# Context in its final layout over a second load queue, feed-forward weights in halves of the chunks, finer query steps and new orders, in a gated cross-attention and mixture-of-experts kernel

## The chip, the cores and the metric

The kernel runs on all 8 cores of one Trainium2 chip. Each core computes 4 of the 32 batches, with no traffic between cores. The metric is the device time in microseconds of the slowest core. The engines are called PE (TensorE, with PEld for its weight loads), DVE (VectorE), ACT (ScalarE), POOL (GpSimd) and SP (SyncE, which here only issues DMAs).

## The reference, cut to what matters

```python
# x (32, 256, 256), ctx_512 (32, 77, 128), 16 heads of 16, 8 experts of 128, top 2
q, k, v = layernorm(x) @ Wq + bq, ctx @ Wk + bk, ctx @ Wv + bv
attn = softmax(q_heads @ k_heads.T / 4)                    # per head, 256 x 77
x = x + tanh(g_xattn) * ((attn @ v_heads) @ Wo + bo)
h = layernorm(x)
coef = top-2 mask of softmax(h @ router) * softmax(h @ router)
routed = sum_e coef[:, e] * ((silu(h @ gate[e]) * (h @ up[e])) @ down[e])
shared = (silu(h @ shared_gate) * (h @ shared_up)) @ shared_down
x = x + tanh(g_ffn) * (routed + shared)
```

## The kernel before

Each engine has a list of steps, written out by hand, which it runs in that order; semaphores join the lists. A step is a small function, such as `scores(b, s)` for batch b and step s, and most names exist on several engines (`gate_up` on PE, `gate_tanh` on ACT, `gate` on DVE or POOL).

**Opening.** SP issues all loads, one after another: x of batch 0, the constants (identity, key mask), the context `cin` with its 77 keys on the partitions, `wk`, `small` (biases and gates), `wq`, `wv`, x of batch 1, `wo`, `wr`, then pieces of the feed-forward weights. `turn_ctx` turns the context on the PE (L297), ACT copies it to `cT` (L493), `keys` (L315) and `values` (L325) multiply it for all four batches at once. `keys_hi` and `keys_lo` split the keys in two parts (ACT, DVE), `keys_spread` (POOL, L895) writes them block-diagonally into `kbd`. `values_out` (ACT, L498) copies the values to `vn`; then SP's `spread_values` copies them in 12 small DMAs (L219) into `vbd`, whose zeroes POOL wrote at the start.

**Attention of a batch.** `norm_stats`, `inv_std1` (POOL), `norm`, `turn_x`, `x_out`, `queries` (L306), `queries_hi` on ACT and `queries_lo` on DVE in two halves of two instructions each. Then eight `scores` (L336) of one accumulation each, with `maxima` on DVE (L680) and `exps` on ACT (L528); only two PSUM banks hold scores, so `scores(s)` waits for `exps(s-2)`. `turn_p` (L355) turns the probabilities in three parts (c = 0, 1, 2), `probs_out` copies them, `attend` (L368) multiplies them by `vbd`. `normalise`, `turn_o`, `attended_out`, `out_proj` (L387), `residual`.

**Feed-forward network of a batch.** `norm2_stats`, `inv_std2` (POOL, L868 and L870), `norm2` (L730), `turn_x2`, `x2_hi`, `x2_lo`, `route` (L413, L415), `top2`, `coefs`, `turn_coefs`, a trip of the coefficients through DRAM and back to every partition (SP, L244 and L251). Ten chunks (two shared, eight experts): `gate_up` (12 matmuls of 256 columns, L434), `gate_tanh`, `gate`, `hidden`, `weighted` (POOL, L912, experts only), `hidden_hi` (ACT, L581), `hidden_lo` (POOL, L917), `down` (6 matmuls, L456). `add_up` and a store end the batch.

**Weights.** Gate, up and down weights lie in DRAM whole. They come in six pieces of 640 KB into `ffn_whole`, which has room for five; `weights_hi` (ACT, L591) writes the rounded part, `weights_lo` the rest, piece 0 on DVE (L802), pieces 1 to 5 on POOL (L922). A gate or up piece is one half of the contraction over all ten chunks, so `gate_up(0, 0)` needs four pieces. The first chunks' tanh and gate tiles and the coefficient rows lie in the same room as `ffn_whole`, so they wait until it is free.

The PE's list puts the attention of batch b + 1 between the chunks of batch b. Its start up to the first chunk:

```python
turn_ctx(); keys(); turn_x(0); values(0); queries(0); bias_through_wo(); values(1); scores(0, 0) ...
turn_p(1, 0, 2); attend(1, 0); turn_x2(0); turn_p(1, 1, 0); scores(1, 6)
scores(1, 7); gate_up(0, 0); gate_up(0, 1); route(0); gate_up(0, 2); gate_up(0, 3); turn_p(1, 1, 1)
```

## Time and profile before

| | |
|---|---|
| median of 3 runs | 184.54 us (184.04 to 184.69) |
| the profiled execution | 184.35 us, of which the span of its slowest core is 181.9 us |
| busy share of the span | PE 90%, PEld 84%, POOL 60%, DVE 57%, ACT 52% |
| spans of the 8 cores | 179.7 to 181.9 us |
| loads of the opening, KB and us from issue to landing | x 256, 3.1 (median of four); constants 70, 2.5; context 154; wk 256, 5.0; small 133, 6.0; wq 256, 5.9; wv 128, 6.0 |
| weight pieces | 640 KB each, six, 9.7 to 12.4 us from issue to landing |

The profile is one execution, read on its slowest core, core 5, unless another is named. A row of a timeline gives the start and the time that the merged instructions cover; in brackets stands the idle time ahead of them with what ended it. "PEclk" is the clock that the PE was granted, as a share of 2.4 GHz; 0.50 is its other level, 1.2 GHz.

### The profile page before, as it was taken

The numbers are of one execution on the slowest core, as the hardware profiler recorded it, in microseconds if no ns is written. First come the engines' busy times: TensorE is split into PE (matmuls) and PEld (weight loads), VectorE is DVE, ScalarE is ACT, GpSimd is POOL, SyncE is SP. The second block draws the span as 40 slices with busy tenths as digits, with TensorE's granted clock in tenths as the row PEclk, the third lists the DMA queues.
The fourth block names the chain that finished last, engine by engine and source line by source line (L and its number), as shares of the span: only waits on it lengthen the run. The fifth ranks groups of instructions, "written<-read, shape, count | busy, mean of one in ns | idle before, by whom it ended". The sixth has DMA issues, their size and how long they took to land.

```text
span 181.9 us, 3582 instructions; the slowest of 8 cores (179.7 to 181.9 us)
## 1 busy us (share of the span) xinstructions
PE 163.0 (90%) x1200; PEld 152.8 (84%) x1200; DVE 104.5 (57%) x308; ACT 93.7 (52%) x282; POOL 108.3 (60%) x127
## 2 busy tenths in 40 slices
PE   0499669788789999999999999999999999999992
PEld 0377458677679999999999989999999999999982
DVE  2056996764878738855464695684425665344421
ACT  2145997857463236986334358765333544334330
POOL 8365098999884227878720367551337664467670
PEclk9999786999999999999999999999999999999999
DMA  4899413600000060000000411006001000241001
GB/s 83 248 306 342 156 33 93 196 4 0 0 4 0 2 231 4 2 4 4 0 0 5 173 58 58 4 4 227 9 0 57 4 0 0 68 182 43 0 0 58
DMA packets 5755, 12.09 MB, mean 66 GB/s; under 512 B 688, under 2 KB 4075, under 8 KB 5227
## 3 DMA queue, kind: packets, MB, share of 16 engines
q1 hardware_dynamic: 5739, 11.88, 20.0%
q8 instruction: 9, 0.15, 0.3%
q14 instruction: 7, 0.06, 0.1%
...
## 4 chain that ended last, share of the span: by engine, by line
PE 61%; DVE 5%; issue 2%; POOL 2%; ACT 1%; DVEq 0%; POOLq 0%; ACTq 0%
PE ps_gu L434 28%; PE ps_d L456 13%; PE ps_c L368 6%; PE ps_s L336 2%; PE ps_a L306 2%; PE ps_c L387 2%; PE ps_b L355 2%; DVE qs L672 2%; PE ps_c L355 1%; PE ps_a L399 1%; PE ps_a L415 1%; POOL h L917 1%; PE ps_a L413 1%; POOL ffn_whole L912 1%; PE ps_b L377 1%
## 5 line engine op out<-in xcount | busy, mean ns | idle before, releaser
L917 POOL TENSOR_TENSOR h<-ffn_whole,h 128x256 fp32r<-128x256 f32 x40 | 29.1, 735 | 23.4 <-ACT h L581 23.1
L434 PE MATMUL ps_gu<-x2T,wg 128*128 128x256 f32 x240 | 36.6, 288 | 0.8 <-issue 0.7
L528 ACT ACTIVATE pr<-ps_s,mx 128x77 f32<-128x77 f32 x128 | 30.1, 341 | 10.3 <-DVE mx L680 10.3
L434 PE MATMUL ps_gu<-x2T,wu 128*128 128x256 f32 x240 | 35.3, 282 | 0.0
L456 PE MATMUL ps_d<-wd,h 128*128 128x256 f32 x240 | 34.0, 286 | 0.5 <-POOL h L917 0.4
L434 PEld LDWEIGHTS ps_gu<-x2T,wg 128*128 128x128 f32 x240 | 31.7, 188 | 1.4 <-issue 1.0
L434 PEld LDWEIGHTS ps_gu<-x2T,wu 128*128 128x128 f32 x240 | 31.6, 188 | 0.0
L456 PEld LDWEIGHTS ps_d<-wd,h 128*128 128x128 f32 x240 | 30.5, 189 | 1.2 <-ACT h L581 0.8
L912 POOL TENSOR_TENSOR ffn_whole<-ffn_whole 128x256 f32<-128x256 f32 x32 | 23.4, 736 | 11.8 <-DVE ffn_whole L791 6.7
L566 ACT ACTIVATE ffn_whole<-ps_gu 128x256 f32<-128x256 f32 x31 | 12.2, 395 | 27.8 <-PE ps_gu L434 27.8
L791 DVE TENSOR_TENSOR ffn_whole<-ps_gu,ffn_whole 128x256 f32<-128x256 f32 x40 | 16.8, 423 | 12.8 <-POOL ffn_whole L904 7.1
L783 DVE SCALAR_TENSOR_TENSOR ffn_whole<-ffn_whole,ps_gu 128x256 f32<-128x256 f32 x31 | 13.0, 418 | 18.4 <-ACT ffn_whole L566 18.4
L581 ACT CAST h<-ffn_whole 128x256 fp32r<-128x256 f32 x40 | 16.5, 415 | 13.7 <-PE ps_d L456 9.2
L895 POOL TENSOR_TENSOR kbd<-kt,consts 128x616 fp32r<-128x616 f32 x16 | 19.3, 1224 | 6.5 <-DVE kt L663 4.6
L368 PE MATMUL ps_c<-vbd,pT 128*128 128x136 f32 (+1 forms) x160 | 20.1, 279 | 0.9 <-DVE pT L690 0.9
L368 PEld LDWEIGHTS ps_c<-vbd,pT 128*128 128x128 f32 (+1 forms) x160 | 19.2, 188 | 1.4 <-DVE pT L690 1.4
L680 DVE TENSOR_REDUCE mx<-ps_s 128x4 f32<-128x308 f32 x32 | 14.4, 472 | 8.6 <-PE ps_s L336 8.4
L336 PE MATMUL ps_s<-kbd,qs 128*128 128x308 f32 x64 | 15.9, 351 | 3.0 <-ACT pr L528 2.5
L336 PEld LDWEIGHTS ps_s<-kbd,qs 128*128 128x128 f32 x64 | 10.7, 208 | 4.7 <-issue 2.6
L904 POOL TENSOR_TENSOR ffn_whole<-ffn_whole 128x256 f32<-128x256 f32 x9 | 6.6, 733 | 12.2 <-ACT ffn_whole L571 12.2
L306 PE MATMUL ps_a<-xT,wq 128*128 128x256 f32 x32 | 9.2, 437 | 1.2 <-DVE xT L659 1.2
L672 DVE SCALAR_TENSOR_TENSOR qs<-ps_a,small,qs 64x256 fp32r<-64x256 f32 x16 | 7.0, 480 | 4.3 <-ACT qs L517 4.2
...
## 6 DMA issues: line engine op xcount, KB each, us to landing
...
ffn_whole<-in_wu SPq DMA_DIRECT2D x2, 640.0 KB, 12.4
...
```

The costliest lines, as they stand in the source:

```text
L336: last = mm(ps_s[:, s % 2, 0:HALF], qs[:, g, t * P:(t + 1) * P], kbd[:, n, g], start=(n == 0), stop=(n == 1))
L368: last = mm(ps_c[:, m * VW:(m + 1) * VW], pT[0:rows, t, at], vbd[0:rows, i, :, m, b], start=(i == 0), stop=(i == NB - 1))
L434: last = mm(ps_gu[:, n_ch % 2, at:at + S], w2[:, w, k, m * P:(m + 1) * P], x2T[:, b % 2, a, k], start=(n == 0), stop=(n == 3 * KD - 1))
L456: last = mm(ps_d[:, t * D:(t + 1) * D], h2[:, n_ch % HBUF, a, t * P:(t + 1) * P], wd[:, w, m], start=(m == 0 and n == 0 and t == 0), stop= ...
L528: last = nc.scalar.activation(pr[:, t, m, at:at + LK], ps_s[:, s % 2, j * LK:(j + 1) * LK], ACT.Exp, bias=mx[:, s, j:j + 1])
L581: nc.scalar.copy(h2[:, n_ch % HBUF, 0], hf[:, n_ch % HBUF]).then_inc(f_hhi, 1)
L680: V.tensor_reduce(mx[:, s], ps_s[:, s % 2, 0:HALF].rearrange("p (j k) -> p j k", j=HPS), AX.X, ALU.max, negate=True).then_inc(a_mx, 1)
L783: V.scalar_tensor_tensor(sg[:, c], th[:, c], 1.0, ps_gu[:, c, 0:S], ALU.add, ALU.mult).then_inc(f_sg_dve, 1)
L791: V.tensor_tensor(hf[:, n_ch % HBUF], ps_gu[:, c, S:2 * S], sg[:, c], ALU.mult).then_inc(f_h, 1)
L895: G.tensor_tensor(kbd[:, :, g].rearrange("p n (j k) -> p n j k", j=HG), kt[:, b, :, g].unsqueeze(2).broadcast_to([P, 2, HG, LK]), key_mask ...
L912: G.tensor_tensor(v, v, coef_rows[:, b % 2, m - NSH], ALU.mult).then_inc(f_hc, 1)
L917: G.tensor_tensor(h2[:, n_ch % HBUF, 1], hf[:, n_ch % HBUF], f32(h2[:, n_ch % HBUF, 0]), ALU.subtract).then_inc(f_hlo, 1)
```

## The change

- The host gives the context turned (128 rows of 4 x 77), and it lands straight in `cT`; `cin`, `turn_ctx` and the copy to `cT` are gone. Context and `wk` are issued by ACT, ahead of its first step.
- `small` is gone: its narrow columns are part of the constants, and the output bias is a load of its own into `bo_gained`.
- `queries_hi` and `queries_lo` run in four quarters of one instruction, each with its own count; `scores` waits for its quarter. The third and fourth `queries_hi` wait for an earlier `queries_lo`.
- `ffn_whole` has room for all six pieces. A gate or up piece is now five chunks over the whole contraction, in the order gate, up, down of chunks 0 to 4, then of chunks 5 to 9. `gate_up(0, 0)` waits for pieces 0 and 1, `down(0, 0)` for piece 2, `gate_up(0, 5)` for 3 and 4, `down(0, 5)` for 5. SP issues pieces 0 to 2 ahead of `spread_values`, pieces 3 to 5 behind it and behind x of batches 2 and 3.
- `hf` is a buffer of its own; the coefficient rows lie in the room of pieces 0, 1 and 3, 4, and their DMAs wait for these pieces only.
- All four lists are in a new order.

```diff
-N_WHOLE = 5
+N_WHOLE = 6
...
+        room = ffn_whole[:].rearrange("p n w -> p (n w)")
+        coef_rows = [room[:, n * 3 * FW:n * 3 * FW + E * S].rearrange("p (e s) -> p e s", e=E) for n in range(2)]
...
+        chunk_room = room[:, E * S:3 * FW]
...
+        hf = sb("hf", [P, HBUF, S])
...
+        for h in range(2):
+            at = slice(h * half * P, (h + 1) * half * P)
+            ffn_pieces += [(w_in[:, :, at], w[:, 0, :, at], w[:, 1, :, at]) for w_in, w in ((wg_in, wg), (wu_in, wu))]
...
             sp.dma_start(consts[:], consts_in).then_inc(l_consts, 16)
-            sp.dma_start(cin[:], ctx_in.rearrange("b k d -> k b d")).then_inc(l_c, 16)
-            sp.dma_start(wk[:].rearrange("p g c -> p (g c)"), wk_in).then_inc(l_wk, 16)
-            sp.dma_start(small[:], small_in).then_inc(l_small, 16)
             sp.dma_start(wq[:], wq_in).then_inc(l_wq, 16)
             sp.dma_start(wv[:], wv_in).then_inc(l_wv, 16)
+            sp.dma_start(bo_gained[:], bo_in).then_inc(l_bo, 16)
...
-                if n == N_WHOLE:
+                if n == 3:
                     spread_values()
                     for b in range(2, B):
                         load_batch(b)
-                    sp.wait_ge(w_flo_dve, 1)
...
+            def ctx_in_place():
+                act.dma_start(cT[:].rearrange("p b k -> p (b k)"), ctx_in).then_inc(l_c, 16)
+                act.dma_start(wk[:].rearrange("p g c -> p (g c)"), wk_in).then_inc(l_wk, 16)
...
-                    pe.wait_ge(a_qlo, 2 * b + g % 2 + 1)
+                    pe.wait_ge(a_qlo, QG * b + g + 1)
...
-                        pe.wait_ge(w_flo_pool, 2 * KD - len(DVE_PIECES))
+                        pe.wait_ge(w_flo_pool, 1)
...
+                if n_ch == half:
+                    pe.wait_ge(w_flo_pool, 4)
...
+                if g > 1:
+                    act.wait_ge(a_qlo, QG * b + g - 1)
...
-                    act.wait_ge(w_flo_pool, len(ffn_pieces) - len(DVE_PIECES))
+                    act.wait_ge(w_flo_pool, 2)
```

The start of the new lists, as far as the first chunks:

```python
# PE
keys(); values(0); turn_x(0); values(1); queries(0)
bias_through_wo(); scores(0, 0); scores(0, 1); scores(0, 2); scores(0, 3); turn_p(0, 0, 0)
scores(0, 4); turn_x(1); scores(0, 5); turn_p(0, 0, 1); turn_p(0, 0, 2); queries(1); scores(0, 6)
scores(0, 7); attend(0, 0); scores(1, 0); turn_p(0, 1, 0); scores(1, 1); turn_p(0, 1, 1)
turn_p(0, 1, 2); scores(1, 2); attend(0, 1); scores(1, 3); scores(1, 4); turn_o(0); out_proj(0)
scores(1, 5); turn_p(1, 0, 0); scores(1, 6); turn_p(1, 0, 1); turn_p(1, 0, 2); scores(1, 7)
attend(1, 0); turn_x2(0); turn_p(1, 1, 0); turn_p(1, 1, 1); turn_p(1, 1, 2); route(0); gate_up(0, 0)
# ACT
ctx_in_place(); keys_hi(0); keys_hi(1); values_out(0); keys_hi(2); keys_hi(3); queries_hi(0, 0)
queries_hi(0, 1); values_out(1); queries_hi(0, 2); queries_hi(0, 3); exps(0, 0); exps(0, 1) ...
queries_hi(1, 3); weights_hi(0); exps(1, 1); exps(1, 2); weights_hi(1); attended_out(0); exps(1, 3)
exps(1, 4); probs_out(1, 0); exps(1, 5); exps(1, 6); exps(1, 7); weights_hi(2); x2_hi(0)
probs_out(1, 1); route_exp(0); gate_tanh(0, 0); weights_hi(3); weights_hi(4); coefs_out(0)
# DVE
invariants(); norm_stats(0); norm(0); ones(); keys_lo(0); x_out(0); keys_lo(1); bv_spread() ...
probs_out(0, 1, 1); probs_out(0, 1, 2); maxima(1, 1); queries_lo(1, 3); maxima(1, 2); wr_lo()
weights_lo(0); normalise(0, 1); norm_stats(2); maxima(1, 3); maxima(1, 4); residual(0); maxima(1, 5)
maxima(1, 6); probs_out(1, 0, 1); probs_out(1, 0, 2); norm2_stats(0); maxima(1, 7); norm2(0)
# POOL
inv_std1(1); keys_spread(1, 0); keys_spread(1, 1); keys_spread(1, 2); keys_spread(1, 3); biased(0)
keys_spread(2, 0); inv_std1(2); biased(1); weights_lo(1); inv_std2(0); weights_lo(2)
keys_spread(2, 1); keys_spread(2, 2); keys_spread(2, 3); weights_lo(3); inv_std1(3); hidden_lo(0, 0)
weights_lo(4); gate(0, 3); weighted(0, 2); weighted(0, 3); hidden_lo(0, 1); hidden_lo(0, 2)
```

## Rows read from the trace of the kernel before

**Rows 1.** The page, part 1: busy us, share of the span, instructions.

```profile
PE 163.0 (90%) x1200; PEld 152.8 (84%) x1200; DVE 104.5 (57%) x308; ACT 93.7 (52%) x282; POOL 108.3 (60%) x127
```

**Rows 2.** Spans and granted TensorE clock of three of the eight cores.

```profile
core 2: 181.9 us, clock 0.972
core 3: 179.7 us, clock 0.987
...
core 5: 181.9 us, clock 0.979
```

**Rows 3.** Timeline: first gate and up matmuls on core 5, then on core 3.

```profile
52.20 0.95 PE L434 MATMUL ps_gu<-x2T,wg 128*128 128x256 f32 x6 [0.74 <-issue]
...
50.30 0.95 PE L434 MATMUL ps_gu<-x2T,wg 128*128 128x256 f32 x6 [0.73 <-issue]
```

**Rows 4.** Windows, core 5: busy per engine, PEclk, DMA share, GB/s.

```profile
52.20:176.80 124.60, 123.90 (x998) 121.48 (x998) 71.39 (x225) 62.15 (x196) 68.90 (x96) 1.00 0.12 42
```

**Rows 5.** Timeline of the opening, core 5: start us, us, engine, line, operation.

```profile
1.73 0.50 SPq L225 DMA_DIRECT2D cin<-in_ctx  x1
2.27 0.42 SPq L226 DMA_DIRECT2D wk<-in_wk  x1
...
6.64 0.77 PE L297 MATMUL ps_c<-consts,cin 77*128 77x77 f32 x4 [6.64 <-DMA cin<-in_ctx]
...
7.92 2.42 PE L315 MATMUL ps_s<-cT,wk 128*128 128x308 f32 x4 [0.51 <-ACT cT L493]
...
19.25 0.59 ACT L498 COPY vn<-ps_c 77x512 f32<-77x512 f32 x1
```

**Rows 6.** Windows of the opening, core 5: last columns are DMA share and GB/s.

```profile
2.50:3.00 0.50, 0.00 (x0) 0.00 (x0) 0.00 (x0) 0.00 (x0) 0.50 (x1) 1.00 1.04 363
...
4.00:4.50 0.50, 0.00 (x0) 0.00 (x0) 0.46 (x5) 0.00 (x0) 0.50 (x1) 1.00 0.41 38
```

**Rows 7.** Timeline: the value copies on core 5, then on core 3.

```profile
19.86 9.46 SPq L219 DMA_DIRECT2D vbd<-vn  x12
...
18.65 9.46 SPq L219 DMA_DIRECT2D vbd<-vn  x12
...
29.58 2.56 PE L368 MATMUL ps_c<-vbd,pT 128*128 128x136 f32 x20 [0.39 <-DMA vbd<-vn]
```

**Rows 8.** Groups by line: count, busy us, mean ns, idle before.

```profile
L895 POOL TENSOR_TENSOR kbd<-kt,consts 128x616 fp32r<-128x616 f32 x16 | 19.3, 1224 | 6.5 <-DVE kt L663 4.6 <-PE ps_s L336 1.9
L922 POOL TENSOR_TENSOR wg<-ffn_whole,wg 128x1280 fp32r<-128x1280 f32 x1 | 2.9, 2919 | 6.1 <-ACT wg L591 6.1
L591 ACT CAST wg<-ffn_whole 128x1280 fp32r<-128x1280 f32 x2 | 2.6, 1276 | 0.0
L802 DVE TENSOR_TENSOR wg<-ffn_whole,wg 128x1280 fp32r<-128x1280 f32 x1 | 1.5, 1494 | 0.0
```

**Rows 9.** Chain that ended last, pieces: start us, us, what.

```profile
55.31 0.11 PE ps_a L415
...
56.09 2.99 PE ps_gu L434 x24
...
59.08 0.44 PE ps_c L355 x4
59.52 0.22 PE ps_b L355 x2
...
66.04 1.74 PE ps_a L306 x8
```

**Rows 10.** Windows: clock low on core 2 and on core 3; queries, core 5.

```profile
21.70:31.60 9.90, 8.88 (x28) 7.13 (x29) 6.88 (x12) 7.65 (x22) 8.31 (x6) 0.50 0.32 83
...
21.50:24.70 3.20, 3.20 (x12) 2.52 (x13) 3.09 (x3) 3.20 (x11) 3.14 (x2) 0.50 0.13 34
...
27.18 3.48 PE L306 MATMUL ps_a<-xT,wq 128*128 128x256 f32 x8 [1.16 <-DVE xT L659]
```

**Rows 11.** Timeline, core 5: the second normalisation beside a POOL instruction.

```profile
48.14 1.61 DVE L730 TENSOR_SCALAR x2h<-x,mv,rstd 128x256 f32<-128x256 f32 x2 [0.60 <-POOL rstd L870]
```

More of the change, by code:

```diff
@@ L466, in _ @@
-            turn_p(1, 0, 1); turn_p(1, 0, 2); attend(1, 0); turn_x2(0); turn_p(1, 1, 0); scores(1, 6)
-            scores(1, 7); gate_up(0, 0); gate_up(0, 1); route(0); gate_up(0, 2); gate_up(0, 3); turn_p(1, 1, 1)
-            turn_p(1, 1, 2); turn_coefs(0); down(0, 0); turn_x(2); down(0, 1); attend(1, 1); gate_up(0, 4)
-            turn_o(1); queries(2); out_proj(1); gate_up(0, 5); down(0, 2); scores(2, 0); scores(2, 1)
-            gate_up(0, 6); down(0, 3); scores(2, 2); turn_x2(1); scores(2, 3); turn_p(2, 0, 0); down(0, 4)
@@ L471, in _ @@
-            gate_up(0, 7); scores(2, 4); gate_up(0, 8); scores(2, 5); turn_p(2, 0, 1); scores(2, 6)
-            turn_p(2, 0, 2); gate_up(0, 9); attend(2, 0); turn_p(2, 1, 0); scores(2, 7); down(0, 5); down(0, 6)
-            down(0, 7); route(1); turn_p(2, 1, 1); turn_p(2, 1, 2); down(0, 8); gate_up(1, 0); gate_up(1, 1)
-            attend(2, 1); gate_up(1, 2); turn_o(2); turn_coefs(1); gate_up(1, 3); turn_x(3); out_proj(2)
-            queries(3); gate_up(1, 4); down(0, 9); scores(3, 0); gate_up(1, 5); gate_up(1, 6); turn_x2(2)
@@ new lines, in _ @@
+            attend(1, 1); turn_coefs(0); gate_up(0, 1); turn_o(1); turn_x(2); gate_up(0, 2); queries(2)
+            gate_up(0, 3); scores(2, 0); down(0, 0); gate_up(0, 4); scores(2, 1); out_proj(1); scores(2, 2)
+            gate_up(0, 5); scores(2, 3); down(0, 1); turn_p(2, 0, 0); down(0, 2); gate_up(0, 6); scores(2, 4)
+            turn_p(2, 0, 1); turn_p(2, 0, 2); scores(2, 5); turn_x2(1); down(0, 3); scores(2, 6); gate_up(0, 7)
+            route(1); scores(2, 7); turn_p(2, 1, 0); down(0, 4); attend(2, 0); turn_coefs(1); gate_up(0, 8)
@@ new lines, in _ @@
+            gate_up(0, 9); down(0, 5); turn_x(3); gate_up(1, 0); queries(3); turn_p(2, 1, 1); turn_p(2, 1, 2)
+            down(0, 6); scores(3, 0); scores(3, 1); gate_up(1, 1); down(0, 7); gate_up(1, 2); scores(3, 2)
+            down(0, 8); down(0, 9); scores(3, 3); attend(2, 1); scores(3, 4); scores(3, 5); gate_up(1, 3)
+            turn_o(2); gate_up(1, 4); turn_p(3, 0, 0); scores(3, 6); out_proj(2); down(1, 0); scores(3, 7)
+            down(1, 1); turn_p(3, 0, 1); turn_p(3, 0, 2); gate_up(1, 5); gate_up(1, 6); down(1, 2); down(1, 3)
@@ L840, in _ @@
-            x_out(2); hidden(0, 2); hidden(0, 3); norm(3); normalise(1, 1); gate(0, 4); hidden(0, 4)
-            queries_lo(2, 0); queries_lo(2, 1); residual(1); norm2_stats(1); maxima(2, 0); maxima(2, 1)
-            gate(0, 5); hidden(0, 5); norm2(1); maxima(2, 2); maxima(2, 3); hidden(0, 6); x2_lo(1); maxima(2, 4)
-            gate(0, 7); hidden(0, 7); maxima(2, 5); probs_out(2, 0, 1); probs_out(2, 0, 2); maxima(2, 6)
-            gate(0, 8); hidden(0, 8); hidden(0, 9); normalise(2, 0); maxima(2, 7); top2(1); coefs(1)
@@ L845, in _ @@
-            probs_out(2, 1, 1); probs_out(2, 1, 2); gate(1, 0); hidden(1, 0); gate(1, 1); hidden(1, 1)
-            normalise(2, 1); gate(1, 2); hidden(1, 2); x_out(3); hidden(1, 3); residual(2); norm2_stats(2)
-            queries_lo(3, 0); queries_lo(3, 1); gate(1, 4); maxima(3, 0); hidden(1, 4); norm2(2); add_up(0)
-            gate(1, 5); hidden(1, 5); maxima(3, 1); maxima(3, 2); hidden(1, 6); x2_lo(2); gate(1, 7); hidden(1, 7)
-            maxima(3, 3); maxima(3, 4); top2(2); coefs(2); gate(1, 8); hidden(1, 8); probs_out(3, 0, 1)
@@ L855, in _ @@
[L855 to L857 removed]
+            invariants(); norm_stats(0); norm(0); ones(); keys_lo(0); x_out(0); keys_lo(1); bv_spread()
+            keys_lo(2); norm_stats(1); queries_lo(0, 0); keys_lo(3); queries_lo(0, 1); maxima(0, 0)
+            queries_lo(0, 2); maxima(0, 1); queries_lo(0, 3); maxima(0, 2); maxima(0, 3); norm(1); maxima(0, 4)
@@ new lines, in _ @@
+            normalise(1, 0); x2_lo(0); probs_out(1, 1, 1); probs_out(1, 1, 2); top2(0); norm(2); coefs(0)
+            normalise(1, 1); gate(0, 0); hidden(0, 0); x_out(2); gate(0, 1); norm_stats(3); hidden(0, 1)
+            gate(0, 2); hidden(0, 2); queries_lo(2, 0); queries_lo(2, 1); maxima(2, 0); queries_lo(2, 2)
+            hidden(0, 3); maxima(2, 1); gate(0, 4); queries_lo(2, 3); residual(1); hidden(0, 4); norm2_stats(1)
+            maxima(2, 2); gate(0, 5); maxima(2, 3); hidden(0, 5); norm2(1); maxima(2, 4); probs_out(2, 0, 1)
```

258 lines of the change are left out of this document (116 added, 142 removed).

## The prediction, made before the changed kernel ran

> **What bounds the kernel now.** The page first: the PE is busy for 163.0 of 181.9 us [rows 1], so a gain has to come out of the remaining stretches, or out of PE work that is taken away. The spans of the cores come next: they run from 179.7 to 181.9 us, and the slow ones have the lower mean clock [rows 2]. Then the timeline at one landmark, the first matmul of the feed-forward network (gate_up(0,0), L434). It starts at 52.20 us on core 5 and at 50.30 us on core 3 [rows 3]; taken off the spans, 129.7 and 129.4 us remain. Cores 0, 1, 2, 4, 6 and 7 give the same remainder within 129.4 to 130.2. The windows say why it is so constant: from 52.2 to 176.8 us the PE is busy for 123.90 of 124.60 us at the full 2.4 GHz (PEclk 1.00) [rows 4]. So behind the landmark the PE's work sets the time; ahead of it, chains between engines do. The end is, by a sum that can be used below: start of gate_up(0,0) + 129.4 us, less what PE work has been moved ahead of it. In the tail six down steps, add_up(3) and a store stand in the same order before and after the change.
>
> Ahead of the landmark I read the timeline in three pieces.
> (a) The opening. The context is issued third on SP at 1.73 us, wk fourth at 2.27; turn_ctx starts at 6.64, and the keys' first matmul at 7.92 [rows 5].
> (b) The values. values_out(1) starts at 19.25 and takes 0.59 [rows 5]; SP then issues twelve small copies into vbd, one after the other, for 9.46 us [rows 7]. On core 3 they run from 18.65 to 28.11, and attend(0,0) at 29.58 is marked as waiting for them [rows 7], 1.5 us past the last issue. On core 5 something else is late as well: queries(1) takes 3.48 us [rows 10] for what takes 1.74 at full clock [rows 9].
> (c) From attend(0,0) to gate_up(0,0): 50.30 − 29.58 = 20.7 us on core 3. It is a chain through DVE, ACT, PE and POOL.
>
> **The change part by part.**
> *Removed PE work.* turn_ctx is 0.77 us and its copy on ACT fills the time up to 7.92: 7.92 − 6.64 = 1.28 us ahead of the keys [rows 5]. The context now lands in its final layout.
> *Context and wk on ACT's queue.* Both are issued about 1 us earlier than wk is now. No row shows a load issued by ACT. From below: x of batch 0 (256 KB), context (154), constants (78) and wk (256) are 744 KB; the opening's fast window moves 363 GB/s, while the one at 4.0 us moves 38 GB/s with the engines 0.41 busy, and that is when the context in its 77-row layout moves [rows 6]. At some 300 KB/us from 2.5 us on, keys could start at about 5.0. From above: 7.92 less 1.0 of earlier issue gives 6.9, which is also what a table load of ACT ahead of the issues would give. wk's own 5.0 us to landing (the page's part 6) from an issue at 1.2 gives 6.2. I take 5.8: the middle, since the slow window falls away. That is 2.1 us earlier. The Trainium skill (DMA: Bandwidth & Descriptors, Why a DMA increments its semaphore by 16 and not by 1) says that a transfer is split over the largest number of engines up to 16 that divides its leading dimension: 11 for 77 rows, 16 for 128. By that rule the trace agrees: engines half idle at 4.0 us.
> *From the keys to the values.* The PE's order is keys (4.27), values(0) 0.83, turn_x(0) 0.48, values(1) 0.83, queries(0) 1.8, with x_out's 0.7 hidden beside values(1). Its end is 5.8 + 8.4 = 14.2. ACT then does two quarter-queries (0.42 each) and values_out(1) (0.59): 15.7. Before, it was 19.84 on core 5, with a weights_hi of 1.28 [rows 8] in front of it; that one moves back. In this stretch keys_lo(1) now stands behind x_out(0) on DVE and so waits for turn_x(0), until about 11.5; keys_spread(0,1) to (0,3) on POOL, 1.22 each [rows 8], follow it and end at 16.7, before scores(0,3) ask for them at 18. Cost nothing; with 1.5 us less cover it would show in exps.
> *The value copies.* Twelve issues, 9.46 us, unchanged and at 15.7 at the head of SP's queue (eleven loads are issued by 7 us): 25.2, and 1.5 to land: attend(0,0) at 26.6. By my walk the scores and exps of batch 0 would let it go at 24.5, because two weights_hi and weights_lo(0) have left ACT and DVE there. So a PE wait of about 2 us for vbd comes in, on every core; the gain up to here is 29.58 − 26.6 = 3.0 us against core 3. Behind these copies SP holds x of batches 2 and 3 and three weight pieces, which land by some 35 us; norm_stats(2) wants its x at 35.5. Nothing.
> *From attend(0,0) to gate_up(0,0).* ACT now has three weights_hi here instead of one (+2.55 us), DVE weights_lo(0) (1.49) [rows 8], while two exps steps of batch 0 (1.85) fall ahead. My walk: attend ends 28.9; DVE is then busy without a gap until 35.7 (normalise, maxima, probs_out, queries_lo, weights_lo(0), normalise(0,1)); turn_o, attended_out, out_proj, residual to 39.6; two maxima, two probs_out, norm2_stats to 42.7; inv_std2 and norm2 to 44.4; turn_x2, weights_hi(2) in front of x2_hi (0.4 us of real waiting), x2_hi, x2_lo, route: 47.6. That is 21.0 us, against 20.7 before. norm2 met a POOL instruction before and took 1.61 us for what takes 1.2 or less elsewhere [rows 11]; POOL is free at that point now, and the 0.4 are in the walk.
> *What lies ahead of the landmark now.* turn_p(1,1,1) and (1,1,2), 0.66, and route(0), 56.09 − 55.31 = 0.78 [rows 9], came after it: 1.44 us of PE work less behind it, 128.0.
> *Weights by halves.* Each piece costs the same: 1.28 on ACT, 2.92 on POOL or 1.49 on DVE [rows 8]. gate_up(0,0) needs pieces 0 and 1 (ready at 41.9), down(0,0) piece 2, gate_up(0,5) pieces 3 and 4. Three or four of the five POOL pieces now fall behind 45 us. POOL has there 2.9 + three keys_spread 3.7 + 2.9 + two small ones and 2.9: piece 4 is ready at 59.2. The PE reaches gate_up(0,5) after 15.7 us of work: 63.3. Cover 4.1 us, cost nothing. hidden_lo(0,0) is ready at 56.3, down(0,0) comes at 58.8. The coefficients' broadcast lands near 60 and POOL asks for it then.
> *Quarter-queries, constants joined, the bias load apart, hf a buffer of its own, no wait for ffn_whole.* Same instructions, finer waits. scores(b,0) can start one or two quarters earlier (under 0.9 us), all ahead of the vbd wait or inside the saturated stretch. Nothing beyond what the walk holds.
>
> **The sum.** 5.8 (keys) + 9.9 + 9.46 + 1.45 = 26.6; + 21.0 = 47.6; + 128.0 = 175.6 us span on a core like core 3. The time is that of the slowest core: now it is 2.2 us behind core 3 [rows 2], and it spends 9.90 us at 1.2 GHz (PEclk 0.50) where core 3 has 3.20 [rows 10], after a stretch in which the PE mostly waited for ACT and DVE. The changed opening waits as much, so I keep 1.7 us, the difference of the landmarks of core 2 and core 3 (52.04, 50.30). Span 177.3. The profiled execution took 184.35 us, 2.45 beyond its span: 179.7 us. The median of the runs, 184.54, is 0.2 above the profiled one, well inside their spread.
>
> **The rivals.**
> *The two queues share one bandwidth, and ACT's table load goes first.* Keys at 6.9, everything 1.1 later: 180.8. For it: the DMA engines are full from 5 us on before. The Trainium skill (DMA: Bandwidth & Descriptors, Issuing engines are not separate DMA queues) says that a second issuing engine saves only the issue time; against it stands that the slow window [rows 6] belongs to a layout that goes. Chance 0.12.
> *No low clock on the path.* The low level falls into the wait for vbd on every core: 178.0. Chance 0.12.
> *POOL holds inv_std2(0).* On POOL's list it stands right behind weights_lo(1), which stands behind biased(1) and inv_std1(2). By the walk that piece ends at 41.9 and inv_std2(0) is wanted at 42.7: cover 0.8 us. If DVE comes to norm_stats(2) later than I think, up to a whole piece, 2.92 us [rows 8], goes onto the chain: 182.6. Chance 0.12.
> *The feed-forward starts and starves.* The moved pieces cost nothing only within 4.1 us of cover. If POOL runs 9 us late there (three more pieces' worth), the PE waits 4.8 us at gate_up(0,5), and the time is 184.5, no change. Against it: POOL is idle 40% of the span. Chance 0.07.
> *Slower: the clock stays at 1.2 GHz through the attention stage.* The new idle time before attend(0,0) comes in the middle of a sparse stretch. Between there and the landmark stand some 16 us of PE work in 21; at half clock they take 16 more, of which 5 are absorbed: 179.7 + 11 = 190.7. It decides (over 185.5) once the low level covers more than some 11 us of that work. Core 2 had 9.90 us of it in one piece and lost 1.7 [rows 10]. The Trainium skill (TensorE: Matmul & The Clock Gate, HAM oscillation) describes kernels that fall back to the low clock after each wait. Chance 0.05.
>
> **How the numbers follow.** The forecast, 179.7, has 0.52. Faster by over 0.5% (under 183.6; 0.5% is about what a measurement of this kernel can tell from no change) are the forecast and the first three rivals: 0.52 + 0.36 = 0.88. Within: 0.07. Slower: 0.05. The range leaves the last two out and takes in the others with the bounds of keys' start (−0.8, +1.1): 176.8 to 183.0.
>
> **What would show it.** Right: keys' first matmul between 5 and 6.9 us; twelve copies of 9.46 us that start at 15 to 16.5 and a PE wait marked DMA vbd of 1 to 3 us before attend(0,0); gate_up(0,0) at 46.5 to 49.5; span less that start at 127.5 to 129. Wrong: attend(0,0) waits for exps, not vbd (the copies were not the bound); the remainder above 130 (the PE starves behind the landmark, with POOL L922 named); POOL L922 ending just ahead of L868; PEclk at 0.5 beyond 30 us.

## The result, and the profile after

The changed kernel takes 200.91 us (median, 200.18 to 201.31), the kernel before 184.62 in the same comparison: a ratio of 1.0905, with a 95% interval of 1.0850 to 1.0959. It is slower by 16 us, where 5 us less were forecast. In every one of these executions some of the eight cores ran most of the time at a granted clock of 0.81, and as the time is that of the slowest core, it is theirs; the kernel before did this in one execution of four (200.88 us).

The profiled execution took 200.71 us. Its cores, with the mean granted clock, against 179.7 to 181.9 us before [rows 2]:

```profile
core 0: 184.4 us, clock 0.972
core 1: 184.5 us, clock 0.971
core 2: 197.9 us, clock 0.851
core 3: 198.7 us, clock 0.850
core 4: 197.7 us, clock 0.851
core 5: 198.8 us, clock 0.850
```

There are two losses in these spans. Cores 0 and 1, whose clock is nearly that of before, are already 3.1 and 3.0 us longer than the same two cores before; the other six lose another 13 to 14 us. The page (of core 5) shows the second as a row of eights, and nearly the same number of matmuls taking more time, 177.0 us against 163.0 [rows 1]:

```profile
PE 177.0 (89%) x1196; PEld 167.2 (84%) x1196; DVE 108.5 (55%) x308; ACT 92.3 (46%) x281; POOL 108.0 (54%) x127
...
PEclk9999699999957988888888888888888888888888
```

For the first loss, core 0 can be laid beside the forecast. Its timeline, up to the landmark, the start of gate_up(0,0) (start us, us, engine, line, operation):

```profile
0.74 0.43 ACTq L491 DMA_DIRECT2D cT<-in_ctx  x1
...
1.20 0.51 ACTq L492 DMA_DIRECT2D wk<-in_wk  x1
...
6.73 1.28 ACT L503 ACT_TABLE_LOAD   x1 [6.73 <-DMA consts<-in_consts]
7.15 2.39 PE L312 MATMUL ps_s<-cT,wk 128*128 128x308 f32 x4 [7.15 <-DMA wk<-in_wk]
...
16.13 0.58 ACT L497 COPY vn<-ps_c 77x512 f32<-77x512 f32 x1
16.74 9.55 SPq L224 DMA_DIRECT2D vbd<-vn  x12
...
27.68 2.57 PE L365 MATMUL ps_c<-vbd,pT 128*128 128x136 f32 x20 [1.00 <-DMA vbd<-vn]
...
48.53 0.96 PE L433 MATMUL ps_gu<-x2T,wg 128*128 128x256 f32 x6
```

On core 3 the value copies start at 17.29 us and on core 5 at 17.27, which is 1.4 and 2.6 us earlier than on the same cores in [rows 7]. attend(0,0) waits for them as forecast, and gate_up(0,0) starts at 48.5 to 49.6 us on the eight cores, against 50.3 to 52.2 before [rows 3]. On the slowest core that is a gain of 2.6 us ahead of the landmark, of 2.9 forecast. Behind it remain 184.4 − 48.53 = 135.9 us, not 128.0. The list of waits of the PE on the same core (total, times, longest) names the place:

```profile
PE ps_a L441 <- DVE coef L778: 5.6, 2, 3.8
```

L441 is turn_coefs, L778 the last step of coefs on DVE. DVE there, then POOL, then the PE:

```profile
49.43 0.16 DVE L753 FIND_INDEX8 topi<-top,lg 128x8 uint32<-128x8 f32 x1
49.51 0.75 DVE L755 TENSOR_TENSOR ex<-lg,top 128x16 f32<-128x16 f32 x1
50.18 0.16 DVE L757 CAST topf<-topi 128x16 f32<-128x16 uint32 x1
50.38 1.15 DVE L760 TENSOR_TENSOR hot<-consts,topf 128x16 f32<-128x16 f32 x2
51.46 4.21 DVE L653 TENSOR_SCALAR xh<-x,mv,rstd 128x256 f32<-128x256 f32 x2
...
56.13 0.17 DVE L778 TENSOR_TENSOR coef<-ex,einv 128x16 f32<-128x16 f32 x1
```

```profile
49.00 3.62 POOL L898 TENSOR_TENSOR kbd<-kt,consts 128x616 fp32r<-128x616 f32 x3
52.59 2.93 POOL L925 TENSOR_TENSOR wg<-ffn_whole,wg 128x1280 fp32r<-128x1280 f32 x1
...
56.37 0.59 PE L441 MATMUL ps_a<-consts,coef 128*8 128x128 f32 x2 [3.83 <-DVE coef L778]
```

norm(2) (L653), in the new order between top2(0) and coefs(0), takes 4.21 us for two instructions whose median is 0.41 each; the second one ends with POOL's weights_lo(3), at 55.5. Not every DVE instruction is held: L753 and L757, in between, keep their 0.16 us. The PE stands still for 3.83 us. Windows of core 0 and then of core 5 (length, busy us of PE, PEld, DVE, ACT, POOL, granted clock, DMA share, GB/s) show the clock behind that wait:

```profile
56.00:61.00 5.00, 4.63 (x23) 4.56 (x23) 1.55 (x6) 1.15 (x3) 0.00 (x0) 0.50 0.18 28
62.00:66.00 4.00, 4.00 (x30) 3.79 (x29) 3.10 (x11) 2.76 (x5) 2.61 (x4) 1.00 0.37 141
66.00:68.00 2.00, 2.00 (x19) 2.00 (x18) 1.07 (x3) 2.00 (x8) 2.00 (x2) 1.00 0.00 0
68.00:184.00 116.00, 110.54 (x894) 108.34 (x892) 65.09 (x190) 53.49 (x173) 69.59 (x93) 1.00 0.11 38
```

```profile
56.00:61.00 5.00, 4.02 (x20) 3.94 (x21) 2.17 (x10) 1.15 (x3) 0.13 (x1) 0.50 0.01 2
62.00:66.00 4.00, 4.00 (x28) 3.79 (x27) 3.04 (x11) 2.18 (x4) 2.00 (x4) 0.96 0.57 229
66.00:68.00 2.00, 2.00 (x19) 2.00 (x18) 1.72 (x4) 1.87 (x6) 2.00 (x1) 0.93 0.00 0
68.00:198.00 130.00, 126.05 (x901) 123.78 (x899) 65.01 (x191) 54.43 (x176) 70.10 (x94) 0.81 0.10 34
```

On both cores it falls to 1.2 GHz (0.50) late in the wait and comes back to 1.00 near 62 us. Then core 0 stays at 1.00, while core 5 falls to 0.81 between 66 and 68 us and keeps it to the end. This asks three questions: what makes the wait, what the wait alone costs, and what brings the 0.81.

### The profile page after: what moved, and what is told of

The parts are those of the page before. It is cut to its first block, busy times and chain, and to the rows that moved or that the text cites. A ratio compares the mean times of both kernels' runs of the same rounds, so it can differ in the third digit from the quotient of the medians.

```text
span 198.8 us, 3582 instructions; the slowest of 8 cores (184.4 to 198.8 us)
## 1 busy us (share of the span) xinstructions
PE 177.0 (89%) x1196; PEld 167.2 (84%) x1196; DVE 108.5 (55%) x308; ACT 92.3 (46%) x281; POOL 108.0 (54%) x127
## 4 chain that ended last, share of the span: by engine, by line
PE 73%; DVE 8%; SPq 4%; DMA 4%; issue 4%; ACT 3%; POOL 2%; ACTq 0%; DVEq 0%; POOLq 0%
PE ps_gu L433 31%; PE ps_d L455 14%; PE ps_c L365 6%; SPq L224 4%; PE ps_c L384 4%; PE ps_s L333 3%; DMA wk<-in_wk 3%; PE ps_a L303 3%; DVE xh L653 2%; PE ps_b L352 2%; ACT pr L528 1%; PE ps_c L352 1%; PE ps_b L374 1%; PE ps_s L312 1%; PE ps_a L396 1%
## 5 line engine op out<-in xcount | busy, mean ns | idle before, releaser
L920 POOL TENSOR_TENSOR h<-hf,h 128x256 fp32r<-128x256 f32 x40 | 29.0, 733 | 28.1 <-ACT h L581 28.0
L433 PE MATMUL ps_gu<-x2T,wg 128*128 128x256 f32 x240 | 41.1, 314 | 0.0
L455 PE MATMUL ps_d<-wd,h 128*128 128x256 f32 x240 | 38.4, 310 | 0.3 <-POOL h L920 0.3
L433 PEld LDWEIGHTS ps_gu<-x2T,wg 128*128 128x128 f32 x240 | 36.3, 224 | 0.3
L915 POOL TENSOR_TENSOR hf<-hf,ffn_whole 128x256 f32<-128x256 f32 x32 | 23.4, 734 | 18.8 <-DVE hf L792 18.7
L898 POOL TENSOR_TENSOR kbd<-kt,consts 128x616 fp32r<-128x616 f32 x16 | 19.4, 1224 | 20.8 <-PE ps_s L333 13.9
L792 DVE TENSOR_TENSOR hf<-ps_gu,ffn_whole 128x256 f32<-128x256 f32 x40 | 16.8, 421 | 11.1 <-POOL ffn_whole L907 8.9
L581 ACT CAST h<-hf 128x256 fp32r<-128x256 f32 x40 | 15.7, 408 | 11.9 <-POOL hf L915 6.9
L518 ACT ACTIVATE qs<-ps_a,consts 64x256 fp32r<-64x256 f32 x16 | 7.5, 471 | 6.8 <-PE ps_a L303 4.4
L674 DVE SCALAR_TENSOR_TENSOR qs<-ps_a,consts,qs 64x256 fp32r<-64x256 f32 x16 | 7.7, 484 | 5.4 <-ACT qs L518 5.0
L907 POOL TENSOR_TENSOR ffn_whole<-ffn_whole 128x256 f32<-128x256 f32 x9 | 6.7, 750 | 5.8 <-ACT ffn_whole L571 5.8
```

What stands on the lines that cost most here:

```text
L433: last = mm(ps_gu[:, n_ch % 2, at:at + S], w2[:, w, k, m * P:(m + 1) * P], x2T[:, b % 2, a, k], start=(n == 0), stop=(n == 3 * KD - 1))
L455: last = mm(ps_d[:, t * D:(t + 1) * D], h2[:, n_ch % HBUF, a, t * P:(t + 1) * P], wd[:, w, m], start=(m == 0 and n == 0 and t == 0), stop= ...
L581: nc.scalar.copy(h2[:, n_ch % HBUF, 0], hf[:, n_ch % HBUF]).then_inc(f_hhi, 1)
L792: V.tensor_tensor(hf[:, n_ch % HBUF], ps_gu[:, c, S:2 * S], sg[:, c], ALU.mult).then_inc(f_h, 1)
L898: G.tensor_tensor(kbd[:, :, g].rearrange("p n (j k) -> p n j k", j=HG), kt[:, b, :, g].unsqueeze(2).broadcast_to([P, 2, HG, LK]), key_mask ...
L915: G.tensor_tensor(v, v, coef_rows[b % 2][:, m - NSH], ALU.mult).then_inc(f_hc, 1)
```

## Experiments

**What makes the wait.** Theory A: every POOL instruction with SBUF operands holds up the DVE instructions of coefs(0) and norm(2), wherever these stand. Theory B: norm(2)'s new place does it, and it is enough to move it.

*Norm(2) ahead of normalise(1, 0)*

```diff
-maxima(1, 7); norm2(0)
+maxima(1, 7); norm2(0); norm(2)
...
-top2(0); norm(2); coefs(0)
+top2(0); coefs(0)
```

> The changed kernel with one step moved on DVE: norm(2), which took 4.21 us just ahead of coefs(0), stands right behind norm2(0), where POOL is free. Theory A (POOL runs three keys_spread and weights_lo(3) without a gap from 49.0 to 55.5 us, and every DVE instruction that reads two SBUF operands, not norm(2) alone, waits for the POOL instruction that runs): coefs(0) still needs two or three such waits and ends at 54 to 56 us, the PE's wait for turn_coefs(0) stays above 2.5 us of the 3.83. Theory B (the place of norm(2) alone): coefs(0) ends at 52, the PE waits under 0.5 us, and the undisturbed cores come down from 184.4 us to about 178.

Measured: 187.35 us, ratio 1.0163 (1.0087 to 1.0239), two executions. The PE still waits 3.3 us. With norm(2) gone, two small instructions of coefs(0), here on core 0, take its part; their usual time is 0.17:

```profile
53.62 1.09 DVE L769 TENSOR_TENSOR hot<-hot 128x16 f32<-128x16 f32 x1
54.63 0.15 DVE L771 RECIPROCAL einv<-esum 128x2 f32<-128x2 f32 x1
54.74 2.81 DVE L773 TENSOR_TENSOR ex<-ex,hot 128x16 f32<-128x16 f32 x1
```

So B falls as the whole cause. The two held instructions read two operands in SBUF each; the reciprocal between them reads one and keeps its 0.15 us.

*POOL waits for coefs(0) ahead of its spreads*

```diff
 weights_lo(2)
+pool.wait_ge(f_cf, 1)
 keys_spread(2, 1); keys_spread(2, 2); keys_spread(2, 3); weights_lo(3)
```

> The changed kernel with one wait added on POOL: ahead of keys_spread(2, 1) it waits for the coefficients of batch 0 (f_cf at 1), so that no POOL instruction runs beside norm(2) and coefs(0). Both theories: norm(2) takes 0.73 us, coefs(0) ends at 51.5 to 52.3, the PE's wait for turn_coefs(0) is under 0.5 us; POOL's later pieces come 2.4 us later, inside the 4.1 us of cover. Undisturbed cores at 177 to 180 us (184.4 before). On the clock: theory C (the drop of the granted clock to 0.81 at 67 us on six cores is the answer to all PEs standing still for 3.8 us and starting together) wants it gone, all cores with a mean clock of 0.96 or more and the time at 180 to 183 us; theory D (the new kernel asks for more power whatever its stall does, because it is denser) wants most runs still at 196 to 200 us with cores at 0.85.

Measured: 182.58 us, ratio 0.9895 (0.9834 to 0.9955). norm(2) is back to 0.73 us in its new place, and the PE doesn't wait at turn_coefs(0) (core 0):

```profile
50.91 0.73 DVE L653 TENSOR_SCALAR xh<-x,mv,rstd 128x256 f32<-128x256 f32 x2
...
52.12 0.17 DVE L778 TENSOR_TENSOR coef<-ex,einv 128x16 f32<-128x16 f32 x1
```

No core is at 0.81, nor at 0.50 behind this place; only core 1 falls to 0.50 later, from 83 to 87 us, behind a wait of 2.2 us at turn_coefs(1). On the chip on which norm(2) early alone was 1.6% slower than before, one added wait on POOL makes the change 1% faster. That shows theory A from the cause's side, for the instructions named; the others of coefs(0) weren't held in the first place.

*Both edits together* (the two diffs above)

> Both edits together: norm(2) early and POOL's wait for the coefficients. Theory A: as with the wait alone, since norm(2) costs only 0.73 us of DVE time once POOL pauses: within 1 us of it, coefs(0) 0.7 us earlier. The clock as there: C wants no drop to 0.81, D wants it in most runs.

Measured: 181.76 us, ratio 0.9862 (0.9805 to 0.9919), spans 178.0 to 179.3. The remainder behind the landmark is 129.3 to 129.5 us on all cores. Against core 0 of the changed kernel (135.9) 6.4 us are gone: 3.8 of them the wait, and 2.5 the low clock behind it, by the PE's busy time from the landmark to the end, 126.18 us there (core 0) and 123.66 here (core 3). That answers the second question.

```profile
48.53:184.40 135.87, 126.18 (x998) 123.50 (x997) 78.72 (x228) 62.19 (x191) 81.19 (x102) 0.97 0.12 40
```

```profile
49.40:178.90 129.50, 123.66 (x997) 121.18 (x997) 73.31 (x226) 62.32 (x191) 81.06 (x102) 1.00 0.12 42
```

**The other steps of the sum**, each on top of both edits.

*values_out(1) ahead of queries_hi(0, 0)*

```diff
-keys_hi(3); queries_hi(0, 0); queries_hi(0, 1); values_out(1)
+keys_hi(3); values_out(1); queries_hi(0, 0); queries_hi(0, 1)
```

> The kernel with both edits (norm(2) early, POOL's wait), and on ACT values_out(1) moved ahead of queries_hi(0, 0), where ACT waits for queries(0) anyway. The theory of the prediction (the twelve value copies on SP, 9.5 us from values_out(1), hold attend(0, 0)): the copies start near 14 us instead of 16.7, the PE's wait of 1.0 us marked DMA vbd is gone, attend(0, 0) starts at 26.6 instead of 27.7 and the span falls by 0.7 to 1.2 us. Rival (exps and queries_hi(1) are as late as the copies): attend(0, 0) starts earlier, but gate_up(0, 0) and the span move by less than 0.3 us, since scores(1, 0) and the DVE chain behind are not earlier.

Measured: 182.03 us, ratio 0.9841 (0.9788 to 0.9894). On cores 0 and 3 the copies start at 14.4 and 14.2 us instead of 17.5, some 3 earlier, but attend(0,0) starts only 1.4 us earlier (27.0 and 27.1) and no longer waits for vbd. So the copies were the bound by 1.4 us there. On the mean of the eight cores the landmark is 1.1 us earlier (48.3 against 49.4) and the span 0.9 us shorter, as the forecast's theory wants, and the rival falls. The time of the slowest core doesn't follow. In the profiled execution it is core 6, 1.9 us behind the next one: its PE waits 2.2 us at turn_coefs(1), and the clock falls to 0.50 for a while behind it (core 6, 80 to 84 us):

```profile
80.00:84.00 4.00, 3.32 (x16) 3.24 (x17) 2.74 (x10) 0.49 (x2) 0.85 (x2) 0.57 0.03 6
```

What holds up the slowest core in the other executions no trace shows.

*A second wait, for coefs(1), ahead of weights_lo(5)*

```diff
-hidden_lo(0, 4); weights_lo(5)
+hidden_lo(0, 4)
+pool.wait_ge(f_cf, 2)
+weights_lo(5)
```

> The kernel with both edits and a second wait on POOL: weights_lo(5) waits for the coefficients of batch 1 (f_cf at 2). Theory A (POOL instructions hold every DVE instruction that reads two SBUF operands): coefs(1) takes 2.6 us from top2 on instead of 5, the PE's wait of 1.8 us for turn_coefs(1) is gone, and the span falls by 1.3 to 1.8 us, if down(0, 5) does not wait for the later piece. Rival: the piece, 3 us later, becomes the wait at down(0, 5), and the span stays within 0.3 us.

Measured: 181.31 us, ratio 0.9825 (0.9781 to 0.9868). The PE's wait of 1.8 us at turn_coefs(1) is gone, but the remainder only falls from 129.4 to 128.9 on most cores, where 1.3 to 1.8 were expected. down(0, 5) doesn't wait for the later piece. New waits stand in its place (core 3):

```profile
PE ps_gu L433 <- DVE hf L792: 0.6, 1, 0.6
PE ps_a L293 <- ACT coefT L587: 0.5, 1, 0.5
```

*Context and wk issued by SP again, behind the constants*

```diff
-ctx_in_place(); keys_hi(0)
+keys_hi(0)
...
 sp.dma_start(consts[:], consts_in).then_inc(l_consts, 16)
+sp.dma_start(cT[:].rearrange("p b k -> p (b k)"), ctx_in).then_inc(l_c, 16)
+sp.dma_start(wk[:].rearrange("p g c -> p (g c)"), wk_in).then_inc(l_wk, 16)
```

> The kernel with both edits, with context and wk issued by SP behind the constants instead of by ACT: the layout alone, one queue. The theory of the forecast's middle (the second queue brings both forward): keys start 0.5 to 1.5 us later than the 7.2 us there, and the span is 0.5 to 1.2 us longer. Rival (the two queues share one bandwidth, and the loads interleave so that wk waits for its share): keys start within 0.4 us of 7.2, or earlier, and the span within 0.4 us; x of batch 0 then lands at 3.6 us again instead of 4.9.

Measured: 182.55 us, ratio 0.9882 (0.9835 to 0.9929), against 181.76 for the same kernel with ACT's queue on another chip. The issues are 1 us later (1.72 and 2.20), yet the keys' first matmul starts at 6.8 to 8.4 us on the eight cores, against 7.1 to 7.7; the landmark is 49.5 to 51.0 against 48.6 to 50.0. The mean of the eight keys' starts is 7.68, against 7.43 there and 7.33 in the kernel with the second wait, which was on this same chip; the mean landmark is 0.5 and 0.3 us later. So the second queue is worth 0.3 to 0.5 us at the landmark; in the time the intervals overlap, and no gain is shown. One more thing is in this trace. On core 5, the core of [rows 6], the slow window is still there, though the context now lands in 128 rows (length, busy us, granted clock, DMA share, GB/s as above):

```profile
3.50:4.00 0.50, 0.00 (x0) 0.00 (x0) 0.00 (x0) 0.00 (x0) 0.50 (x1) 1.00 0.43 45
```

So such a window comes without the 77-row layout too.

*All four edits* (norm(2) early, both waits of POOL, values_out(1) early)

> The changed kernel with four edits in the hand-written orders: norm(2) early, POOL's wait for coefs(0), POOL's wait for coefs(1), and values_out(1) ahead of queries_hi(0, 0). Alone on top of the first two, the third cut the part behind the first gate/up matmul from 129.3 to 128.9 us, and the fourth moved that matmul from 49.2-50.0 to 47.7-48.9 us on most cores. If the gains add up, the first gate/up matmul is at 47.7 to 48.9, the remainder 128.9, the slowest core 177.8 or less, and the time 180.3 (179.8 to 181.0). If the opening is bound by when x and the weights land, not by the order of ScalarE, the time stays at the 181.3 to 181.8 of the single edits.

Measured: 181.64 us, ratio 0.9844 (0.9810 to 0.9877). The gains of the single edits don't add up in the time (180.3 was expected). One of the seven executions had two cores at a mean of 0.82 and took 197.50 us, though this kernel has no wait at turn_coefs(0). It is the changed kernel mended, 1.6% faster than the kernel before and no better than with the first two or three edits.

**What brings the 0.81.** Theory C: a common wait of the PE at turn_coefs(0) does it in any kernel. Theory E: it depends on where and when the kernel runs.

*The kernel before, with a wait of 4.45 us at the same step*

```diff
 dve.wait_ge(f_exp, b + 1)
+if b == 0:
+    for n in range(3):
+        V.memset(idle[:], 0.0).then_inc(w_idle, 1)
+        dve.wait_ge(w_idle, n + 1)
```

> The kernel before with idle time put in: three dummy memsets of 1536 columns (about 1.6 us each) on DVE ahead of coefs(0), at 58 us, so that the PE stands at turn_coefs(0) for about 4 us on all cores at once, and nothing else changed. Own cost 4 us plus about 2 for the low level after it: undisturbed cores at 186 to 188 us. Theory C: the granted clock falls to 0.81 on some of the cores within 8 us of the PE's return, in most runs, and the time is 198 to 204 us. Theory D: it stays out as in most runs of the kernel before, and the time is 188 to 191 us.

Measured (chip 3): 190.10 us, ratio 1.0320 (1.0252 to 1.0389); no core of 0.81 in four executions. The wait of 4.45 us costs 6.0 us of time. The changed kernel with its own wait wasn't run on this chip, so this alone doesn't tell C from E.

*The changed kernel again, on chip 0*

> The changed kernel as it is, beside the other three and the kernel before. Its first six executions all had 2 to 6 cores at a mean clock of 0.85 and took 200.2 to 201.3 us; the kernel with norm(2) moved, whose PE stands still nearly as long, had none and took 187.4. Theory C (the drop to 0.81 belongs to this kernel's stall, which 4.5 us of idle time in the kernel before did not bring about): again 200 us in most executions. Theory E (the drop depends on where and when it runs, not on the kernel): here 186.5 to 188 us in most executions, and the kernel's own loss against the kernel before is 1.5 to 2%.

Measured: 201.13 us, ratio 1.0922 (1.0858 to 1.0987). In all six executions 4 to 8 cores have a mean of 0.85. The kernel before had it in 2 of 11 on this chip, and the three kernels without the wait above (values early, second wait, one queue), on this same chip, in none of 12.

*Waits of other lengths, on chip 2.* Both edits with five idle 128x512 memsets ahead of coefs(0); the changed kernel with POOL's wait between its third spread and weights_lo(3); and norm(2) early with one memset. The edit of the second, and that of the first (the third has it with `range(1)`):

```diff
 keys_spread(2, 3)
+pool.wait_ge(f_cf, 1)
 weights_lo(3)
```

```diff
 dve.wait_ge(f_exp, b + 1)
+if b == 0:
+    for n in range(5):
+        V.memset(idle[:], 0.0).then_inc(w_idle, 1)
+        dve.wait_ge(w_idle, n + 1)
```

> The kernel with norm(2) early and POOL's wait for coefs(0), which never showed a granted clock of 0.81, with five idle 128x512 VectorE memsets put ahead of coefs(0), so that the PE waits about 4 us at turn_coefs(0), as long as in the changed kernel, but with POOL idle. Theory L (a PE wait of this length at this place in the changed kernel's layout brings the later clock of 0.81): 0.81 on several cores in nearly every execution, 198 to 201 us. Theory P (it takes POOL's work beside the stall as well, or something else of the changed kernel's order): no 0.81, 181.8 plus the wait and the low clock behind it, 187 to 189 us.

> The changed kernel with one edit: POOL's wait for coefs(0) between its three keys_spread and weights_lo(3), norm(2) where the change has it. The three keys_spread still run beside norm(2), weights_lo(3) no longer beside coefs(0). By the lock of two-operand VectorE instructions beside POOL, norm(2)'s long instruction still takes about 3 us more, coefs(0) is free: the PE waits about 1.0 us at turn_coefs(0) instead of 3.8. If the later clock of 0.81 needs the long wait, none is seen and the time is 183 to 184 us. If it comes with norm(2) behind the stall or with the kernel's layout, 0.81 stays and the time is 197 to 200.

> The kernel with norm(2) early alone (PE wait of 3.3 us at turn_coefs(0), POOL at work beside it, no granted clock of 0.81 that set the time in its two executions), with one idle 128x512 VectorE memset ahead of coefs(0), so that the wait grows to about 4.1 us, beyond the 3.8 of the changed kernel. Theory L (length of the wait decides): 0.81 on several cores, 198 to 201 us. Theory N (it takes norm(2) in its late place): no 0.81, 187.4 plus 0.8 plus up to 0.8 for a longer low clock, 188 to 189 us.

Measured: 185.47, 184.46 and 188.81 us, ratios 1.0067 (1.0040 to 1.0093), 1.0003 (0.9978 to 1.0029) and 1.0229 (1.0180 to 1.0279). The first missed its aim, because coefs(0) ends 1.7 us ahead of the PE's need there, and so did the third on six of the eight cores, because the memset ran while POOL held up coefs(0) anyway. The PE's waits on core 0 of the three:

```profile
55.19 0.38 PE L443 MATMUL ps_a<-consts,coef 128*8 128x128 f32 x2 [1.56 <-DVE coef L784]
```

```profile
54.71 0.38 PE L441 MATMUL ps_a<-consts,coef 128*8 128x128 f32 x2 [1.27 <-DVE coef L778]
```

```profile
57.13 0.59 PE L443 MATMUL ps_a<-consts,coef 128*8 128x128 f32 x2 [3.29 <-DVE coef L784]
```

In the profiled executions the clock doesn't even fall to 0.50 behind the first two, and 0.81 comes in none of 20 executions; with the third it comes in one of four (201.44 us, two cores).

*Waits of 4 us, made in three ways, on chip 8.* Nine memsets with both edits (POOL idle beside the wait), four with POOL's wait behind the spreads (norm(2) late), seven with norm(2) early (POOL at work); the edits are the same with `range(9)`, `range(4)` and `range(7)`:

> norm(2) early, POOL waiting for coefs(0), nine idle 128x512 VectorE memsets ahead of coefs(0). Five of them gave a PE wait of 1.56 us at turn_coefs(0), at 0.66 us apiece from one start to the next, so nine give 4.2 us, longer than the changed kernel's 3.8, with POOL idle beside it. If the length of the wait decides on the later clock of 0.81: several cores at 0.81 in most executions, 199 us or more. If it needs POOL's work beside the wait: none, and 185.5 plus 2.6 us of wait plus up to 3 us of low clock behind it, 188 to 191 us.

> The changed kernel with POOL's wait for coefs(0) between its three keys_spread and weights_lo(3), and four idle memsets ahead of coefs(0): the PE wait of 1.27 us grows by 4 x 0.66 to 3.9 us, as long as in the changed kernel and with norm(2) in the same place, but weights_lo(3) comes after it. If 0.81 comes with this and not with norm(2) early, norm(2)'s place decides; if it comes with both, the length does (199 to 202 us); if with neither, POOL's work beside the wait does (184.4 plus 2.6 plus up to 3 us of low clock: 187 to 190 us).

> norm(2) early alone, with seven idle memsets ahead of coefs(0), so that they end behind POOL's instructions: the PE wait grows from 3.3 to 4.4 us, with POOL at work beside the first 3 us of it. If length decides, or POOL's work and length together: 0.81 in most executions, 199 to 202 us. If norm(2)'s late place decides: seldom, as with the 3.3 us wait, and 188.8 plus 1.1, 189.5 to 190.5 us.

Measured: 201.58, 201.00 and 201.01 us; waits of 4.2, 3.9 and 4.3 us, but 8.2 us on cores 2 and 6 of the third, which stayed out of 0.81 in that execution. 4 of 4, 4 of 4 and 4 of 6 executions have cores at 0.81. So it comes without POOL's work beside the wait, and without norm(2)'s late place. But on this chip the kernel before showed it too, in 3 of 7, and no changed kernel without the wait was run here, so what the wait adds rests on chip 0. What remained was whether it goes with the chip.

*Three kernels on chip 6*: the kernel before with its wait of 4.45 us, the changed kernel as it is, and norm(2) early.

> The kernel before with three idle 128x1536 VectorE memsets ahead of coefs(0), a PE wait of 4.45 us there, which gave 190.1 us and no clock of 0.81 in four executions on another chip. On the same chip as the changed kernel: if a wait of this length brings 0.81 in any layout and only the chip was at fault, most executions show it and the median is 203 to 206 us. If the layout or the moment decides (this wait ends some 7 us later than the changed kernel's), it is 190 again while the changed kernel shows 0.81.

> The changed kernel, unchanged, beside the other two on one chip. It had 0.81 on 4 to 8 cores in all 12 executions so far. If the chip decides, there are chips on which it has none: 186 to 187 us (the undisturbed cores' 184 to 185 and what lies around the span). If the kernel decides: 201 us.

> The changed kernel with norm(2) early, a PE wait of 3.3 us. If 0.81 grows likelier with the wait, it comes in some executions and not in others, between the kernels with none (0 of 34) and those with 3.8 and more: a median of 187 or 201 us. If it is all or nothing with the kernel on this chip, all executions agree.

Measured: 190.58, 187.89 and 187.04 us, ratios 1.0357 (1.0312 to 1.0401), 1.0226 (1.0165 to 1.0288) and 1.0153 (1.0109 to 1.0198). No core at 0.81 in any of 12 executions, though the changed kernel's PE waits the same 3.8 us, falls to 0.50 and comes back to 1.00 (core 3):

```profile
57.00:62.00 5.00, 3.92 (x19) 3.84 (x20) 2.26 (x10) 1.15 (x3) 0.22 (x1) 0.50 0.01 2
64.00:68.00 4.00, 4.00 (x29) 3.79 (x29) 2.93 (x10) 2.79 (x5) 2.90 (x4) 1.00 0.40 166
68.00:185.00 117.00, 112.51 (x910) 110.32 (x909) 66.17 (x193) 55.50 (x180) 71.32 (x94) 1.00 0.10 37
```

Executions with cores at 0.81 to 0.85, of all, sorted by the PE's wait at turn_coefs(0):

| chip | kernel before, no wait | changed, none to 1.6 us | 3.3 us | 3.8 us or more |
|---|---|---|---|---|
| 0 | 2 of 11 | 0 of 12 | | 6 of 6 |
| 8 | 3 of 7 | | | 12 of 14 |
| 2 | 0 of 23 | 1 of 27 | 1 of 4 (4.3 on two cores) | |
| 3 | 0 of 7 | 0 of 8 | 0 of 2 | 0 of 4 (kernel before) |
| 6 | 0 of 7 | | 0 of 4 | 0 of 4, and 0 of 4 (kernel before) |

The first comparison, whose chip isn't known, had 6 of 6 for the changed kernel and 1 of 4 for the one before. So how often it comes goes with the chip, or with the hour, since each chip was measured in one session only. On chip 0 the wait makes it nearly certain: 6 of 6 with it, 0 of 12 without. Theory C falls as "in any kernel, anywhere"; whether a wait in the kernel before would do it on chip 0 or 8 isn't shown.

## Why the prediction was wrong

*The step that failed* is the one that kept the remainder behind the landmark constant ("behind the landmark the PE's work sets the time", 128.0 us), and within it *Weights by halves*. That step walked POOL's queue, with the three keys_spread and the 2.9 us piece behind them, for when its results come, and found 4.1 us of cover (the time by which a result may come later before the PE waits for it); it didn't ask what those 6.6 us do to DVE, where the new order puts top2(0), norm(2) and coefs(0) beside them. The contention was on the table: [rows 11] was read for norm2(0) and taken as 0.4 us of gain. turn_coefs(0) has about 4.0 us of cover (gate_up(0,0) and attend(1,1)); without POOL coefs(0) ends more than 1 us ahead of it, with POOL 3.8 behind. Price: 3.8 us of wait and 2.5 of low clock. On a chip where the clock does nothing more, the changed kernel is 2.3% slower: the sign was wrong by this alone. The other 13 us come of the 0.81, whose cause stays open; the prediction had no term for it.

*Keys at 5.8*: measured 7.15 on core 0 and 7.1 to 7.7 on the others, just outside the upper bound given (6.9). That the keys wait for wk was right; the term that was mis-sized is how long wk takes, 5.95 us from its issue at 1.20, where 4.6 were put in and 5.0 read before. Over the eight cores the keys start 0.6 us earlier than before (7.30 against 7.94), not 2.1. The reason for going below 6.2 was that the slow window falls away. On core 5 it did (no half microsecond from 2.5 to 7.5 us moves under 170 GB/s), yet wk took its 6 us. And with one queue the window is there in the new layout, so the runs don't bear out the reading of [rows 6] as a matter of the 77 rows, nor the count of engines read with it. Of the rival "two queues share one bandwidth", the first half fits: the constants land 5.5 us after their issue instead of 2.5 (core 5), and 1 us of earlier issue brings the keys 0.2 to 0.4 us. Its other half doesn't: ACT's table load comes behind the issues, at 6.73.

*Keys to values, copies, landing*: 9.9 + 9.46 + 1.45 forecast; 9.6, 9.55 and 1.4 measured. attend(0,0) at 27.68 instead of 26.6 is the keys' 1.35 less 0.3.

*attend(0,0) to gate_up(0,0)*: 21.0 forecast, 20.85 measured, and 20.8 to 20.9 in every kernel with the new order. The walk held as a sum; inv_std2(0) was not held up, so that rival falls.

*The 1.7 us kept for the slowest core*: the landmarks lie 1.1 us apart, not 1.7. The slowest is at 49.6, where 47.6 + 1.7 = 49.3 was forecast. That it came so near is in part luck: core 3, for which 47.6 was meant, has 49.2.

*1.44 us of PE work moved ahead*: right as work (from the landmark on the PE of core 3 is busy 1.66 us less with both edits than before, 123.66 against 125.32) and wrong as time. It went into the 1.8 us wait at turn_coefs(1), where weights_lo(5) stands beside the second coefs, and, when that was removed, in part into two waits of 0.5 and 0.6. The remainder came down by 0.5 at most.

*The rivals.* "Starts and starves" had the place roughly (POOL, behind the landmark) and the wrong victim: the PE never waited for a weight piece. "Slower: the clock stays at 1.2 GHz through the attention stage" didn't happen; the low clock came behind the landmark. Two of the signs named for being wrong came: a remainder above 130, but without a wait for POOL's pieces, and 0.50 beyond 30 us. Where POOL's work is out of coefs' way, two terms are left between 181.76 and the 179.7 forecast: the slowest core's landmark (50.0 instead of 49.3) and the remainder (129.3 instead of 128.0). No rival had the clock of 0.81. The Trainium skill (TensorE: Matmul & The Clock Gate, Part 1) describes such a level, 13/16, which a peak-current limit gives a whole die soon after a third core of it starts dense matmuls. The trace has the level but not the rest, and there the measurement decides: cores 0 and 1 stay at 1.00 while 2 and 3 on the same die are at 0.81, and the kernel before, dense on all eight cores, had no core at it in 37 executions on chips 2, 3 and 6.
